# Graph network kernel: second layer's first gathers wait for a counted part of g, and edge lists load as 112 and 15 rows

### What does this kernel compute?

```python
# layer 1: relational messages, GRU cell, norm
msg = h[edge_src] + relvectors[edge_rel]
red = jax.ops.segment_sum(msg, edge_dst, num_segments=h.shape[0])
x = _layernorm(x + _gru_cell(red, h, w_ih, w_hh, b_ih, b_hh))
# layer 2: graph convolution over the same edges plus loops, norm
vals = deg_rsqrt[src] * deg_rsqrt[dst]
h = x @ W.T
out = jax.ops.segment_sum(vals[:, None] * h[dst], src, num_segments=N)
x = _layernorm(x + out)
```

### Which lines change?

**Edge lists.** Each list's 127 full rows are loaded by two DMAs, of 112 and of 15 rows (`SPLIT` = 112); the short row stays. `s_edges` is waited for to 144 in place of 96.

**First gathers of layer 2.** DVE counts on the chip how many node tiles the first chunk of 26624 edges can ask for (`tiles_needed`). With these edges it is 13 of the 49. SP waits, after its loop of layer 1, for these g tiles to be stored, then for the last step that reads group 100 of layer 1, and frees two groups of layer 2's ring; then for the last step that reads group 101, and frees two more. POOL itself waits for all of g only ahead of the second chunk. Its lists of layer 2 lie in four places of `ids` in place of two. SP signals the first two groups of layer 2 (`first_groups(1, ...)`) after the first two `own_rows` DMAs and ahead of its wait for the last g; its loop over layer 2 still stands behind all `own_rows`.

**List of the first chunk.** `marks(0)` and `extract(0, ...)` move from the tail into the node stage, behind its fourth tile. They use another PSUM bank and another scratch buffer.

**Last one-hots.** In the last two steps of layer 1 DVE makes no more one-hots for two steps that don't exist; these would write into the ring.

**Fills.** ACT starts five DMAs, beside steps 15, 23, 31, 39 and 47 of layer 1, that copy 1.28 MB of `x` each into `gdram`, all 6250 rows together. ACT waits for them before it stores the first g. `RING1`, `half`, `base` and `ahead` have the values that give the ring of 4 as before.

```diff
             for t, a in ((dst_i, dst), (src_i, src), (typ_i, etype)):
-                sp.dma_start(t[0:REAL_P, :], a[0:REAL_P * C].rearrange("(p c) -> p c", c=C)).then_inc(s_edges, 16)
+                for p, z in ((0, SPLIT), (SPLIT, REAL_P)):
+                    sp.dma_start(t[p:z, :], a[p * C:z * C].rearrange("(p c) -> p c", c=C)).then_inc(s_edges, 16)
                 sp.dma_start(t[REAL_P:REAL_P + 1, 0:REAL_C],
                              a[REAL_P * C:E].rearrange("(p c) -> p c", p=1)).then_inc(s_edges, 16)
...
+            def released(n, table, at, steps):
+
+                done = sp.value_load(table[0:1, bass.ds(at, 1)], min_val=1, max_val=steps)
+                sp.wait_ge(s_mm[n], done)
+
+            def first_groups(n, ring, h):
+
+                for s in range(ring // 2):
+                    arrived(n, 0, s, h)
...
+            first_groups(0, S, H)
             groups(0, free_i, NG, S, H, J)
+            for k in range(2):
+                stored = sp.value_load(need[0:1, k:k + 1], min_val=16, max_val=(NT + 1 - k) // 2 * 16)
+                sp.wait_ge(s_gst[k], stored)
+                sp.sem_inc(s_go, 1)
+            for s in range(RING1 // 2):
+                released(0, free_i, NG - S + s, J)
+                sp.sem_inc(s_free[1], 2)
...
             own_rows(0, OWN_A // 2, P)
             own_rows(OWN_A // 2, OWN_A - OWN_A // 2, P)
+            first_groups(1, RING1, H1)
             for k in range(2):
...
@@ -550,13 +576,14 @@
                     pool.wait_ge(s_free[n], i * ring + (s + 1))
                     pool.sem_inc(s_go, 1)
                     if ahead and s == ring - 1:
-                        stage(n, ring * h, known, i + 1, 1 - p)
+                        stage(n, ring * h, known, i + 1, (p + 1) % (2, 4)[n])
...
             pool.wait_ge(s_ids[0], C // (S * H) + 1)
-            for k in range(2):
-                pool.wait_ge(s_gst[k], (NT + 1 - k) // 2 * 16)
-            for _ in range(S1):
-                pool.sem_inc(s_free[1], 1)
...
             for g in range(CH):
                 a = g * turns
-                stage(1, S1 * H1, s_tix, a, a % 2)
-                with pool.Fori(0, turns // 2) as i:
-                    for p in range(2):
-                        issue(1, gdram[:, :], S1, H1, D, s_tix, i * 2 + (a + p), (a + p) % 2)
-                issue(1, gdram[:, :], S1, H1, D, s_tix, a + turns - 1, a % 2, False)
+                stage(1, S1 * H1, s_tix, a, a % 4)
+                if g == 1:
+                    for k in range(2):
+                        pool.wait_ge(s_gst[k], (NT + 1 - k) // 2 * 16)
+                with pool.Fori(0, turns // 4) as i:
...
+            def tiles_needed():
+
+                ends, half = rowset[0:1, 0, :], (NT - 1) // 2
+                for k, first, least in ((0, 1, ALU.add), (1, 0, ALU.max)):
+                    step(V.tensor_scalar(rowset[0:1, 6, 0:half],
+                                         ends[:, first:first + 2 * half].rearrange("p (a b) -> p a b", b=2)[:, :, 0],
+                                         float(G * P), None, ALU.is_lt, ALU.add, accum_out=below[0:1, 0:1]))
+                    step(V.tensor_scalar(need[:, k:k + 1], below[0:1, 0:1], 16.0, 16.0, ALU.mult, least))
...
-            def node_beside(t, u, tiles, now=None, more=True):
+            def node_beside(t, u, tiles, now=None, more=True, last=False):
 
                 j = t + WIN
-                at = hots(j + 2, (u + 2) % U, tiles, lambda: sums_at(j))
+                at = sums_at(j) if last else hots(j + 2, (u + 2) % U, tiles, lambda: sums_at(j))
...
-            dve.wait_ge(s_edges, 96)
+            dve.wait_ge(s_edges, 144)
             dve.wait_ge(s_bias, 3)
+            tiles_needed()
...
+                if i == 0:
+                    extract(0, sums1[:, 0:2 * G])
...
             for u in range(2 * U):
-                tiles = node_beside(U + 4 * W8 + u, u, tiles, None, u < 2 * U - 1)
+                tiles = node_beside(U + 4 * W8 + u, u, tiles, None, u < 2 * U - 3, u > 2 * U - 3)
...
-                if t == J - WIN:
-                    dve.wait_ge(s_acc[0], J + 2)
-                    extract(0, ttyp.bitcast(F32))
...
+            def fill(piece):
+
+                rows_each = N // FILLS
+                act.dma_start(gdram[piece * rows_each:(piece + 1) * rows_each, :].rearrange("r d -> (r d)").rearrange("(a n) -> a n", n=800),
+                              x[piece * rows_each:(piece + 1) * rows_each, :].rearrange("r d -> (r d)").rearrange("(a n) -> a n", n=800)
+                              ).then_inc(s_src_in, 16)
+
             act.sem_inc(s_part, SUB // 2)
             for j in range(FIRST, WIN):
                 t, odd = (j - FIRST) // 2, (j - FIRST) % 2
+                if t % 4 == 3 and odd and t // 4 < FILLS:
+                    fill(t // 4)
...
+            act.wait_ge(s_src_in, 96 + FILLS * 16)
...
             for u in range(U):
                 node_beside(u, u, BATCHES + u - 1 if 0 < u < 3 else None)
+            marks(0)
...
             pe.wait_ge(s_acc[0], J + 2)
-            marks(0)
```

More of the change, by code:

```diff
@@ L36 @@
 FULL = E // P
+SPLIT = REAL_P // 16 * 16
 REST = E - FULL * P
@@ L47 @@
 FG = 7
+FILLS = 5
 U = 4
@@ L56 @@
 S1 = 4
+RING1 = 4
 NG1 = G // H1
@@ L85 @@
 EPS = 1e-5
[L86 to L87 removed]
+assert NG1 + NT - 1 == J1 and PUTS[-1][0] + PUTS[-1][1] == ROOTS[-1] and S == S1 == U and NB - THIRDS * U == 2 and WIN + 3 * U + 4 * W8 == J and BATCHES + 2 == NB and WIN % U == 0 and (J1 - (3 * THIRDS + 2) * U) % (5 * U) == 0 and not any(t % U for t in ROOTS) and NT % 2 == 1 and NT % FG == 0 and NG % (2 * S) == 0 and NG1 // S1 % 4 == 1 and C % (2 * SC) == 0 and J % U == 0 and J1 % U == 0
+assert C * P >= E and C % (S * H) == 0 and RND % U == 0 and SUB % CH == 0 and NG1 % S1 == 0 and CH * NG1 % RING1 == 0 and RING1 * H1 <= S * H and RING1 * D * H1 <= S * H * RS and G % PB == 0
 assert WIN >= NG + U and B * SUB <= 1024 and FIRST + 2 * (NT - 1) + 1 < WIN
@@ L417, in arrived @@
                 sp.sem_inc(s_grp[n], 1)
+            def released(n, table, at, steps):
[4 more added lines that the diff above has]
+                    arrived(n, 0, s, h)
             def groups(n, table, count, ring, h, steps):
-                arrived(n, 0, 0, h)
-                arrived(n, 0, 1, h)
+                ahead = ring // 2
                 sp.wait_ge(s_plan_rd, n + 1)
@@ L425, in groups @@
                     for s in range(ring):
-                        done = sp.value_load(table[0:1, bass.ds(i * ring + s, 1)], min_val=1, max_val=steps)
-                        sp.wait_ge(s_mm[n], done)
+                        released(n, table, i * ring + s, steps)
                         sp.sem_inc(s_free[n], 1)
-                        arrived(n, i + (s + 2) // ring, (s + 2) % ring, h)
-                for s in range(2, ring):
+                        arrived(n, i + (s + ahead) // ring, (s + ahead) % ring, h)
+                for s in range(ahead, ring):
                     arrived(n, count // ring - 1, s, h)
+            first_groups(0, S, H)
             groups(0, free_i, NG, S, H, J)
+            for k in range(2):
[5 more added lines that the diff above has]
+                sp.sem_inc(s_free[1], 2)
             def own_rows(t, tiles, rws):
@@ L452, in _ @@
             own_rows(NT - 1, 1, LAST)
-            groups(1, free1_i, CH * NG1, S1, H1, CH * J1)
+            groups(1, free1_i, CH * NG1, RING1, H1, CH * J1)
             def put(t, tiles, rws):
@@ L537, in _, with lists @@
                                    ).then_inc(s_chunk, 16)
+            def lists(n, p):
+                return ids[:, p, :] if n == 0 else ids[:, p // 2, p % 2 * S1 * H1:(p % 2 + 1) * S1 * H1]
             def stage(n, width, known, i, p):
@@ L542, in stage, with issue @@
                     pool.wait_ge(known, i + 1)
-                Q.tensor_copy(ids[:, p, 0:width], tidx[:, bass.ds(i * width, width)]).then_inc(s_ids[n], 1)
-            def issue(n, source, ring, h, stride, known, i, p, ahead=True):
+                Q.tensor_copy(lists(n, p), tidx[:, bass.ds(i * width, width)]).then_inc(s_ids[n], 1)
+            def issue(n, source, ring, h, stride, known, i, p, ahead=True, base=0):
                 pool.wait_ge(s_ids[n], i + 1)
@@ L569, in _, with half @@
             pool.wait_ge(s_ids[0], C // (S * H) + 1)
-            for k in range(2):
-                pool.wait_ge(s_gst[k], (NT + 1 - k) // 2 * 16)
-            for _ in range(S1):
-                pool.sem_inc(s_free[1], 1)
             turns = NG1 // S1
+            def half(p):
+                return p * S1 % RING1
             for g in range(CH):
                 a = g * turns
-                stage(1, S1 * H1, s_tix, a, a % 2)
-                with pool.Fori(0, turns // 2) as i:
-                    for p in range(2):
-                        issue(1, gdram[:, :], S1, H1, D, s_tix, i * 2 + (a + p), (a + p) % 2)
-                issue(1, gdram[:, :], S1, H1, D, s_tix, a + turns - 1, a % 2, False)
```

(9 more changed lines are left out.)

18 lines of the change are left out of this document (10 added, 8 removed).

### What did one profiled run look like?

The page is one execution under the profiler, slowest core; times in us unless marked ns, Lnnn a source line. Parts: engine busy times, 40 slices in busy tenths (PEclk is TensorE's granted clock), DMA queues, the critical chain, the costliest instruction groups (busy, mean ns, idle before and its releaser), DMA issues.

```text
span 2285.3 us, 42580 instructions
## 1 busy us (share of the span) xinstructions
PE 1952.7 (85%) x9408; PEld 1477.3 (65%) x9408; DVE 1715.0 (75%) x3013; ACT 908.9 (40%) x3068; POOL 1611.7 (71%) x1763
## 2 busy tenths in 40 slices
PE   2689989799999989999946889798887998777996
PEld 1567767567777767777725667576665776565885
DVE  5299998999999967888856777577866876444676
ACT  0100000246666544444435776176724776000123
POOL 6577777777777767776307777777777777777772
PEclk7889999899999999999968999999999999999998
DMA  4344444444444456665515333333333333333334
GB/s 137 91 132 142 153 146 145 131 141 143 142 141 141 141 158 184 192 187 180 187 56 169 106 105 106 105 105 106 106 105 105 104 107 105 104 106 105 106 104 154
DMA packets 133583, 296.05 MB, mean 130 GB/s; under 512 B 30854, under 2 KB 67232, under 8 KB 133366
## 3 DMA queue, kind: packets, MB, share of 16 engines
q0 software_dynamic: 79872, 218.21, 33.2%
q10 hardware_dynamic: 36800, 58.47, 7.5%
q1 hardware_dynamic: 16694, 16.78, 2.3%
HBM read 261.34 MB, written 32.00 MB: 128 GB/s over the span
## 4 chain that ended last, share of the span: by engine, by line
PE 38%; POOL 18%; issue 14%; DMA 11%; DVE 9%; SPq 4%; DVEq 3%; ACT 1%; POOLq 0%; ACTq 0%
PE ps L1635 23%; POOL rows L556 18%; DMA rows<-gdram,ids 9%; PE ps L1831 4%; SPq L410 2%; PE ps L1833 2%; PE ps L1851 2%; PE ps L1789 2%; DVE sums L848 2%; PE ps L1699 1%; PE ps L1821 1%; SPq L426 1%; DVE sums L911 1%; PE ps L1781 1%; DVEq L753 1%
## 5 line engine op out<-in xcount | busy, mean ns | idle before, releaser
L1635 PE MATMUL ps<-rows,onehot 128*128 x5632 | 1355.6, 394 | 219.3 <-SPq L417 142.8
L1635 PEld LDWEIGHTS ps<-rows,onehot 128*128 128x128 f32 x5632 | 1060.7, 193 | 449.6 <-issue 277.6
L556 POOL DMA_INDIRECT rows<-in_x_dram,ids x832 | 797.5, 959 | 284.9 <-issue 238.7
L556 POOL DMA_INDIRECT rows<-gdram,ids x832 | 787.9, 947 | 252.3 <-issue 209.2
L831 DVE TENSOR_TENSOR sums<-sums,ps 128x256 f32 x400 | 167.1, 418 | 340.1 <-PE ps L1635 325.9
L802 DVE SCALAR_TENSOR_TENSOR onehot<-tkey,node_p,ps 128x512 f32<-128x512 f32 x403 | 297.9, 739 | 9.9 <-issue 7.7
L848 DVE TENSOR_TENSOR sums<-ps,sums 128x800 f16<-128x800 f32 (+1 forms) x156 | 215.4, 1414 | 1.2 <-issue 1.2
L746 DVE SCALAR_TENSOR_TENSOR onehot<-tkey,node_p,ps 128x1024 f32<-128x1024 f32 x154 | 195.7, 1271 | 1.8 <-DVE steps_i L725 1.0
L1408 ACT ACTIVATE rows<-rows,a 128x208 f16<-128x208 f16 x312 | 116.2, 454 | 192.4 <-DVE rows L740 192.4
L1362 ACT COPY sums<-ps 128x256 f32<-128x256 f32 x49 | 18.3, 373 | 339.1 <-PE ps L1691 325.7
L1408 ACT ACTIVATE wT<-rows,a 128x208 f16<-128x208 f16 x312 | 116.1, 454 | 92.5 <-DVE rows L740 92.5
(11 more groups left out here) (281 smaller groups left out, 1986.2 us busy)
## 6 DMA issues: line engine op xcount, KB each, us to landing
xpd<-sums ACTq DMA_DIRECT2D x48, 384.0 KB, 3.3
sums<-xpd ACTq DMA_DIRECT2D x48, 384.0 KB
rows<-in_x_dram,ids POOLq DMA_INDIRECT x832, 2.8
rows<-gdram,ids POOLq DMA_INDIRECT x832, 2.8
xt<-in_x_dram ACTq DMA_DIRECT2D x96, 128.0 KB, 2.3
gdram<-sums ACTq DMA_DIRECT2D x48, 128.0 KB
out_dram<-sums SPq DMA_DIRECT2D x5, 896.0 KB
sums<-gdram SPq DMA_DIRECT2D x4, 896.0 KB
```

Source lines behind the costliest of these rows:

```text
L556: pool.indirect_dma_start(rows[:, at:at + D], None, source, bass.IndirectOffsetOnAxis(ap=ids[:, p, s * h + k:s * h + k + 1], axis=0)).then ...
L1635: prod = M.matmul(ps[:, h, 0:width], onehot[:, u % U, k, :], rows[:, bass.ds(at + k * stride, width)], start=(k == 0), stop=(k == q - 1))
```

### How fast was the old version?

| what | value |
|---|---|
| time, median of 3 runs | 2290.62 us (2290.11 to 2294.85) |
| the profiled execution's own time | 2287.15 us |
| span of its instructions | 2285.3 us |
| PE busy | 1952.7 us (85%) |
| DVE busy | 1715.0 us (75%) |
| POOL busy | 1611.7 us (71%) |
| ACT busy | 908.9 us (40%) |
| TensorE clock granted, mean | 0.958 of full |

### What happened to the run time?

Change in run time: -1.1%.

| | before | after |
|---|---|---|
| median | 2291.91 us (2290.11 to 2294.85) | 2267.01 us (2262.67 to 2268.4) |
| ratio, 95% interval | | 0.9887 (0.9868 to 0.9905) |
| profiled execution, its own time | 2287.15 us | 2262.67 us |
| span | 2285.3 us | 2260.9 us |

The change makes the kernel 24.9 us faster by medians; 2263 was forecast. A second set of executions of both kernels, taken later, gave a smaller gain: 2273.97 against 2294.84 us, 20.9 us. So the time is right within the range, and the sum of the prediction was a few us too good. The rest of this text finds out which of its terms.

A forecast was written before the change was run, and what follows sets the result against it. Layer 2 goes at POOL's pace, layer 1 by turns at DVE's, POOL's and PE's. 16.2 + 12.3 + 0 - 1 = 27.5 us off 2287.15 gives 2259.7; the median, 3.5 us higher, is 2263 us, range 2254 to 2275.

The forecast's parts named there:

- Part 1: Split edge loads at the start: PE's first step 27 us earlier, of which POOL's limit lets 16.2 us arrive.
- Part 2: Early gathers at the start of layer 2: gather 17 at 1208.8 in place of 1221.13, a gain of 12.3 us.
- the restart: Start of layer 2: SP frees nothing before 1208.4, so POOL's gather 17 starts about 1208.8.
- under PE's own steps: End of layer 1: sixteen early gathers, 20 us, are in by 1142 while PE does its own steps.
- the lighter DMA: Start of layer 2: without the gathers of 1201 to 1208, SP may get out up to 1 us earlier.
- Part 3: One-hots left out gain up to 1.3 us, extract and marks in the node stage lose 1.3; together 0.
- Part 4: Five fills in layer 1, each 7.8 us of DMA beside gathers: 1 us lost, ends 0 and 39 us.
- landings of over 8 us: Sign around the five fills: gathers landing that late, with PE waiting for them, would speak for the fills.
- the slower rival: Fills hold ACT's loads, stores and landing gathers 7.8 us each, nothing regained: 39 us lost, 2301 us; chance 0.04.
- the loads were fast: Against the rival that split edge loads still block SP at the start, leaving only 12.3 us: 2278 us; chance 0.05.
- POOL restarted early: Against the rival that POOL starts layer 2 no sooner, leaving only 16.2 us: 2274 us; chance 0.08.
- step 48 did not come before 363: Layer 1: before 363 would mean PE's whole lead kept, 23.3 us, 2255 or 2253 us; chance 0.08.

The follow-up runs named there:

- split kernels: Two measurements of before with only the edge lists loaded as 112 and 15 rows, split_only and split_again: 2270.83 us and 2276.44 us.
- before_again: The kernel before, unchanged, run and profiled a second time: 2292.38 us against 2290.85, ratio 1.0004.
- split_again: Before with only the edge lists loaded as 112 and 15 rows, second time with more rounds: 2276.44 us against 2294.84, ratio 0.9923.
- after_again: The changed kernel, unaltered, run again as control in a later set: 2273.97 us, ratio 0.9907.
- last_96_10: The changed kernel with the last node tile's two loads of 106 rows split into 96 and 10 rows: 2260.99 us, ratio 0.9863.
- one_whole: The changed kernel with only the type list loaded whole again, as 127 rows: 2266.23 us, ratio 0.9884.
- two_whole: The changed kernel with the type and source lists loaded whole again, as 127 rows: 2266.09 us, ratio 0.9887.
- whole_loads: The changed kernel with all edge lists loaded again as 127 rows each: 2284.09 us against 2292.72 for before, ratio 0.9953.
- own_on_act: The changed kernel with the last six own_rows DMAs started by ACT in place of SP: 2262.29 us, ratio 0.9871.
- all_four: The changed kernel with fills 40 steps later, first extract two tiles later, last tile's loads as 96 and 10 rows, last six own_rows from ACT: 2264.67 us.
- split_only: Before with only the edge lists loaded as 112 and 15 rows, first time: 2270.83 us against 2292.72, ratio 0.9902.
- tidy: The changed kernel with the fills 40 steps later and the extract two tiles later: 2264.74 us, ratio 0.988.

### Why was the prediction right, and what was mis-sized?

I compare with means over the profiled executions of the table, since one alone has 2 us of chance in it.

**Part 1, 16.2 us: right.** 17.2 us at step 151 in the two split kernels. The 16.2 us were POOL's stops in one execution; before_again has 12.8 + 6.1 = 18.9 us of them, and the mean of both, 17.5, is nearer to what step 151 gained. The mechanism was named rightly: PE 26 us earlier, POOL's waits of the earlier trace rows gone, PE still waiting for POOL's groups near step 48, and everything behind shifted alike. The Trainium skill, "DMA: Bandwidth & Descriptors", section "Why a DMA increments its semaphore by 16 and not by 1", said how 112, 15, 127 and 106 rows spread over the engines. This case agrees: with the last load of 127 rows alone under way in before (68 to 75 us) the DMA share is 0.06, one engine of 16, at 25 GB/s; no start behind 112 or 15 rows waits, one behind 127 waits 10 to 23 us, and 106 rows in one piece take 10.5 us.

**Part 2, 12.3 us: right in kind, 9.1 in size.** From step 151 to g17 it is 84.6 us in the mean of the four kernels without early gathers, and 75.4 in the six with them, SP's own_rows and the last load whole. Two terms were left out. The first is the restart: gather 17 came 1.66 us behind SP's last start (1195.97 to 1197.63), and 1.64 to 1.66 us in all six, where I had put 0.4. SP reads a step number and waits in between, as the chain of waits of after shows (start us, length us, what):

```profile
1193.07 2.54 SPq L458
...
1196.04 0.49 SPq L426
```

The second is my "under PE's own steps". The early gathers and own_rows' first two loads, 2.4 MB, meet the load of a node tile that ACT starts at 1115.20. That load is 9.37 us in after's chain; at the same place of split_again it landed in 4.4. DVE's timelines of before, after and after_again at the tile that uses it:

```profile
1136.90 0.69 DVE L1050 TENSOR_TENSOR sums<-ps,sums 128x512 f32<-128x512 f32 x1 [0.57 <-PE ps L1833]
```

```profile
1124.65 0.69 DVE L1090 TENSOR_TENSOR sums<-ps,sums 128x512 f32<-128x512 f32 x1 [2.86 <-DMA sums<-xpd]
```

```profile
1128.92 0.69 DVE L1090 TENSOR_TENSOR sums<-ps,sums 128x512 f32<-128x512 f32 x1 [4.74 <-DMA sums<-xpd]
```

All ten kernels with early gathers wait for this load, 2.6 to 4.7 us, and none of the four others does. PE's next product of four 128x512 matmuls starts 9.4 to 11.3 us behind step 151 in the ten and 9.1 or 9.2 in the four. So the early transfers cause this wait. No kernel had the early gathers without own_rows beside them, so which of the two does it stays open.

From step 151 to the last g it is 65.1 us in the six kernels (62.9 to 68.7) and 63.0 in the four (61.9 to 64.6): 2.1 us more. Of these 0.9 are the later start of that product. 0.5 lie behind the last store of g: SP starts its next DMA 4.4 or 4.5 us after it, before 4.0, and no run shows why. The rest goes with the clock of the same product, which was at half in three of the six and in one of the four (last section). With 1.3 of the restart, and less 0.2 that SP's starts were shorter (8.7 us in the mean of the six, 8.9 in the four), that is the 3.2 us that lack. The 0.2 is all that came of the lighter DMA, for which I had hoped up to 1 us.

**Part 3, 0 us: mis-sized, about -1.9.** Steps 108 to 116 take 68.6 us without the early extract and 71.2 in the seven kernels with it in its first place. Of these 2.6 us, 1.9 come back in every trace. Step 111, with PE's marks, takes 7.9 us in place of 7.3, and step 112, with the extract, 8.7 or 8.8 in place of 7.4. The other 0.7 lie in steps 108 to 111, which spread by over 1 us without the extract too, and in one slow step of last_96_10. I had put 1.3 of loss and 1.3 of gain. DVE's timeline of after shows the extract:

```profile
833.49 0.41 DVE L1091 TENSOR_TENSOR sums<-ps,bias 128x256 f32<-128x256 f32 x1
834.02 0.37 DVE L1076 TENSOR_SCALAR sums<-ps 128x208 f32<-128x208 f32 x1
...
836.13 0.27 DVE L1082 CAST tidx<-sums 128x208 int32<-128x208 f32 x1
836.73 1.28 DVE L786 SCALAR_TENSOR_TENSOR onehot<-tkey,node_p,ps 128x1024 f32<-128x1024 f32 x1 [0.33 <-DVE tidx L1082]
```

The 2.7 us from 834.02 to 836.73 stand in one piece ahead of a one-hot and of a tile's chain DVE, ACT, PE. DVE's slack of 49 us in the earlier trace rows was an average. It hid half of the extract, and PE had none to give back. The 1.3 us gained by the one-hots left out can't be seen: their place is the tail, which waits for loads and for PE.

**Part 4, -1 us: right.** Step 48 at 368.4 in the mean of after, after_again, one_whole and two_whole, 367.5 in the split kernels: 0.9 us for five fills. The six kernels with early fills, whole_loads aside, have 368.5, the five with split lists and without them 367.2: 1.3 us. Two traces of before are 2.6 us apart here, so this is small beside chance. The landings of over 8 us that I had named as a sign for the slower rival did come, once in after, but PE made up for them, as the sum had it.

**Sum.** 17.2 + 9.1 - 1.9 - 0.9 = 23.5 us against the 27.5 of the prediction; the two sets of executions gave 24.9 and 20.9. Step 151 comes 3.7 us later in the mean of after, after_again, one_whole and two_whole than in the split kernels; 2.8 of these are the last two terms, and 0.9 stand in no place that repeats. The forecast of 2263 was met to 4 us partly since the first set was a good draw. No rival held: the loads were fast, POOL restarted early, step 48 did not come before 363, and no fill was paid in full.

### What carries over to other kernels?

A long wait at a start is worth what the next limit leaves of it: here 17 of 26 us, and the last 6 of them nothing. Look for that limit in the engine that had a slack before, and test it by giving part of the gain back. Work moved into a stretch where one engine is full is paid in full on that engine (marks, 0.6 us of PE), and in part on one that feeds it (the extract, 1.3 or 1.4 of DVE's 2.7 us), whatever share that one has free. And a transfer that starts early is not free because its own result is: list what else is in flight at that time.

### What did the runs show of the hardware?

**Gathers have two speeds, by execution.** In ten of fourteen profiled executions a gather of layer 2 takes POOL 947 or 948 ns, in four 950 or 951. Page lines of after_again, against those of after above:

```profile
L583 POOL DMA_INDIRECT rows<-gdram,ids x832 | 790.8, 950 | 331.8 <-issue 211.0
L583 POOL DMA_INDIRECT rows<-in_x_dram,ids x832 | 804.2, 967 | 266.5 <-issue 241.4
```

From g17 to the last step that is 1041.2 to 1041.4 in place of 1038.9 to 1039.5 us, own_on_act and all_four left aside. Before with split lists shows both, and so does the change, so the code doesn't decide it. I don't know what does.

**The tail's length goes with the clock of one product.** In the tail the granted clock falls to half, the 1.2 GHz level, in spells, and the first fall can come a tile earlier. PE's timelines of after, then of after_again, at the same tile:

```profile
1132.25 0.27 PE L1862 MATMUL ps<-ident,sums 128*16 128x128 f32 x1 [0.55 <-ACT sums L1477]
1133.68 1.96 PE L1881 MATMUL ps<-wT,sums 128*128 128x512 f32 x4 [1.16 <-DVE sums L1091]
```

```profile
1135.63 0.27 PE L1862 MATMUL ps<-ident,sums 128*16 128x128 f32 x1 [1.55 <-ACT sums L1477]
1137.91 3.75 PE L1881 MATMUL ps<-wT,sums 128*128 128x512 f32 x4 [2.02 <-DVE sums L1091]
```

After_again had stood idle 3.6 us in two waits ahead of the product, behind the late load, and does it at half clock, in 3.75 us; after had stood 1.7 us and takes 1.96. In after the clock falls one tile later.

In eight of the fourteen executions this product takes 1.95 or 1.96 us, in six 2.8 to 3.8. In the first kind the way from step 151 to the last g is 61.9 to 64.0 us, in the second 64.6 to 68.7; with the last load split it is 59.9 against 62.0 and 62.2. The late load doesn't decide it alone. In two_whole the product starts late, 10.4 us behind step 151, and keeps the full clock; in split_only it starts at 9.2, as in before, and loses it. Before with split lists and the change each show both kinds.

**A copy from DRAM to DRAM** of 1.28 MB, with the gathers beside it, has the DMA engines at 0.93 of their time and 323 GB/s in the 6.7 us behind its start, where tidy without it has 0.58 and 179. POOL goes on starting gathers. No trace shows when the copy lands, so my 7.8 us stay unmeasured.
